# A second tile of K|V rows per sixteen supers fetched by SyncE, with Q and x read from one joint table

**Trace summary.** One profiled execution on the slowest core, in us unless ns is written; L12 is line 12 of the kernel. 1 busy time (PEld: TensorE's weight loads), 2 busy tenths in 40 slices (PEclk: granted clock), 3 DMA queues, 4 the chain that ended last, 5 costly groups with the idle time before them and its releaser, 6 DMA issues.

```text
span 2073.5 us, 39939 instructions
## 1 busy us (share of the span) xinstructions
PE 1531.4 (74%) x9945; PEld 1250.0 (60%) x9945; DVE 1028.7 (50%) x2276; ACT 427.8 (21%) x1154; POOL 1559.0 (75%) x1660
## 2 busy tenths in 40 slices
PE   6987867777777777777777686776777767667676
PEld 4666656566666555666555565665656656556565
DVE  6766654544545445445445444444444444444444
ACT  3332212221222212112112111111211111112111
POOL 7777777777777777777777777777777777777776
PEclk9998988877778888779878767668776777877876
DMA  8623333333333333333333333333333333333332
GB/s 184 151 75 102 107 91 95 97 90 93 94 95 94 95 89 96 94 89 101 89 94 95 89 88 91 92 89 88 89 93 89 88 89 93 90 88 88 95 89 64
DMA packets 246638, 197.25 MB, mean 95 GB/s; under 512 B 151527, under 2 KB 218683, under 8 KB 246397
## 3 DMA queue, kind: packets, MB, share of 16 engines
q0 software_dynamic: 52768, 105.55, 19.5%
q10 hardware_dynamic: 62584, 55.47, 9.1%
q1 hardware_dynamic: 131170, 35.08, 7.5%
HBM read 179.48 MB, written 16.42 MB: 94 GB/s over the span
## 4 chain that ended last, share of the span: by engine, by line
POOL 45%; issue 19%; PE 15%; ACTq 7%; DVE 6%; ACT 2%; DMA 2%; SPq 1%; POOLq 1%; DVEq 0%
POOL acc L469 34%; POOL kv L469 12%; ACTq L323 4%; PE wide L1183 2%; PE bank_pair L1074 2%; PE wide L1192 2%; PE bank_pair L1133 2%; ACTq L316 2%; PE bank_pair L1168 2%; DVE msg L913 2%; DMA out<-out_win 1%; PE wide L1193 1%; PE bank_pair L1071 1%; PE wide L1185 1%; DVE prod L896 1%
## 5 line engine op out<-in xcount | busy, mean ns | idle before, releaser
L469 POOL DMA_INDIRECT acc<-kv_table,idx_slot x1184 | 1117.5, 944 | 361.0 <-issue 356.1
L469 POOL DMA_INDIRECT kv<-kv_table,idx_slot x381 | 359.5, 944 | 116.2 <-issue 115.9
L1183 PE MATMUL wide<-msg,onehot 128*64 128x64 f32 x1664 | 169.6, 257 | 344.7 <-DVE msg L913 323.9
L1183 PEld LDWEIGHTS wide<-msg,onehot 128*64 128x64 f32 x1664 | 138.2, 164 | 388.2 <-issue 333.7
L1133 PE MATMUL bank_pair<-w_edge,attrT 128*128 128x128 f32 x1664 | 318.8, 350 | 0.0
L1133 PEld LDWEIGHTS bank_pair<-w_edge,attrT 128*128 128x128 f32 x1664 | 270.1, 246 | 64.0 <-issue 64.0
L933 DVE TENSOR_TENSOR out_win<-wide,x_win 128x64 f32<-128x64 f32 x207 | 46.5, 224 | 495.2 <-ACT carry L605 234.4
L1168 PE MATMUL bank_pair<-q_win,onehotT 128*128 128x128 f32 x1664 | 291.4, 334 | 0.0
L1168 PEld LDWEIGHTS bank_pair<-q_win,onehotT 128*128 128x128 f32 x1664 | 275.2, 250 | 0.0
L1130 PE MATMUL bank_pair<-b,ones 3*128 3x512 bf16 x208 | 97.5, 469 | 165.0 <-ACT attrT L585 155.5
L605 ACT COPY carry<-wide 64x64 f32<-64x64 f32 x414 | 85.3, 206 | 628.4 <-PE wide L1185 427.8
(11 more groups left out here) (116 smaller groups left out, 1466.4 us busy)
## 6 DMA issues: line engine op xcount, KB each, us to landing
attr<-in_edge_attr ACTq DMA_DIRECT2D x207, 256.0 KB
acc<-kv_table ACTq DMA_DIRECT2D x1536, 0.5 KB
acc<-kv_table,idx_slot POOLq DMA_INDIRECT x1188
q_win<-q_table SPq DMA_DIRECT2D x416, 16.0 KB
x_win<-in_x SPq DMA_DIRECT2D x416, 16.0 KB
out<-out_win SPq DMA_DIRECT2D x416, 16.0 KB
kv<-kv_table,idx_slot POOLq DMA_INDIRECT x381
kv_table<-kvq_out SPq DMA_DIRECT2D x10, 560.0 KB
```

The lines of the kernel that those rows point to most:

```text
L469: pool.indirect_dma_start(kv[k][:, t, :], None, kv_table, bass.IndirectOffsetOnAxis(idx_slot[k][:, t:t + 1], 0)).then_inc(kv_gathered[k], 16)
L1183: last = nc.tensor.matmul(win_ps[lower, :], onehot[k % HOT][:, g, 0, :], msg[k % 2][:, g, 0, :], start=g == 0, stop=first and g == G - 1)
```

**Timings so far.**

| | before |
|---|---|
| time, median of 3 runs | 2073.64 us (2073.13 to 2075.58) |
| the profiled execution: time, span | 2075.46 us, 2073.5 us |
| busy: TensorE, VectorE, ScalarE, GpSimd | 74%, 50%, 21%, 75% |
| chain that ended last: GpSimd's gathers, "issue" | 45%, 19% |
| first product of K with the edge features on VectorE (super 0) | 148.6 us |
| first gather into a slot, last one begun | 104.0 us, 2061.9 us |
| SyncE, issue of one store of half a window; of a pair of Q or x loads | 0.52 us; about 1.12 us |
| ScalarE's queue, load of ten row numbers to registers, median | 1.187 us |

**Reference program.**

```python
h = jnp.maximum(_layernorm(x, axis=-1), 0.0)
Qh, Kh, Vh = ((h @ W + b).reshape(n, H, D) for W, b in ((WQ, bQ), (WK, bK), (WV, bV)))
Eh = (edge_attr @ WE + bE).reshape(-1, H, D)
score = Kh[src] * Qh[dst] * inv_sqrt_d * Eh
score = jnp.exp(jnp.clip(score.sum(-1, keepdims=True), -5.0, 5.0))
msg = Vh[src] * score
out = x + jax.ops.segment_sum(msg, dst, num_segments=n)
```

**Patch.** Q and x now stand in one table with rows of 512 bytes. The Q half is stored by the prologue; the x half is copied from the input, HBM to HBM, in one transfer that SyncE issues behind the last stores of K, V and Q. A window of Q and of x is loaded by one transfer per half, into one of four buffers instead of two each, and the first windows wait for the copy. SyncE no longer waits for the Q matmul or for the window sum before it loads; it waits for what the store of its step waits for. It keeps the window positions in registers until the store four supers later. After the loads of a super it fetches ten rows of the last tile of slot 12, as ScalarE does for slot 14, and GpSimd leaves that tile out. The row numbers of the last sixteen supers have buffers of their own.

```diff
+ACT_SLOT, SP_SLOT, ROW_TILE = 14, 12, TILES - 1
+QX = 4
-    q_table = nc.dram_tensor("q_table", (N, F), FP32).ap()
+    qx_table = nc.dram_tensor("qx_table", (N, 2 * F), FP32).ap()
...
-            return [t for t in range(TILES) if k != ROW_SLOT or t != ROW_TILE]
+            return [t for t in range(TILES) if k not in (ACT_SLOT, SP_SLOT) or t != ROW_TILE]
...
+            sp.dma_start(qx_table[:, F:2 * F], x).then_inc(x_copied, 16)
+
+            def load_window(base, k):
                 for half in range(HALVES):
+                    rows = slice(half * WINDOW, (half + 1) * WINDOW)
+                    sp.dma_start(qx_win[k % QX][rows, half::HALVES - half, :],
+                                 qx_table[bass.ds(base[half], WINDOW), :].rearrange("n (a f) -> n a f", f=F)).then_inc(qx_loaded[k % QX], 16)
...
-            def loads(sup, k, store, first=False):
-                s = k % 2
-                if store:
-                    done = window_bases(sup - STORE_LAG)
-                    store_window(sup - STORE_LAG, s, 0, done[0], first)
-                base = window_bases(sup)
-                sp.wait_ge(qe_done, sup - 1)
-                load_q(base, s)
-                if store:
-                    store_window(sup - STORE_LAG, s, 1, done[1], first)
-                sp.wait_ge(win_added, sup - 1)
-                load_x(base, s)
+            def loads(sup, k, bases, first=False):
+
+                done = bases[k - STORE_LAG] if k - STORE_LAG in bases else window_bases(sup - STORE_LAG)
+                store_window(sup - STORE_LAG, k % 2, 0, done[0], first)
+                bases[k] = window_bases(sup)
+                load_window(bases[k], k)
+                store_window(sup - STORE_LAG, k % 2, 1, done[1], first)
+
+            def fetch(i, k, numbers=row_idx_sp):
+                if k >= ROW_TURNS:
+                    return
+                if k == 0:
+                    sp.wait_ge(sp_idx_loaded, 16 * i)
+                    sp.sem_inc(sp_fetch_begun, 1)
+                    sp.wait_ge(msg_done, UNROLL * (i - 1) + SP_SLOT + 1)
+                    sp.sem_inc(sp_fetch_begun, 1)
+                fetch_rows(sp, SP_SLOT, k, row_numbers(mybir.EngineType.SP, numbers, k), (0, ROWS), sp_rows_fetched)
...
+            sp.wait_ge(x_copied, 16)
             for s in range(2):
                 sp.wait_ge(q_stored[s], 32 * (NCHUNK // 2))
-            for s in range(2):
-                load_q(first_bases[s * HALVES:(s + 1) * HALVES], s)
-                load_x(first_bases[s * HALVES:(s + 1) * HALVES], s)
+            for k in range(QX):
+                load_window(first_bases[k], k)
...
                     for k in range(UNROLL):
-                        loads(UNROLL * i + k, k, True)
+                        loads(UNROLL * i + k, k, bases)
+                        fetch(i, k)
+                        if k == ROW_TURNS:
+                            load_row_idx(sp, (UNROLL * (i + 1) + SP_SLOT) * SUPER, row_idx_sp, sp_idx_loaded)
```

More of the change, by code:

```diff
@@ L73 @@
 HOT = 4
-ROW_SLOT, ROW_TILE = 14, TILES - 1
+ACT_SLOT, SP_SLOT, ROW_TILE = 14, 12, TILES - 1
 ROWS = 10
 ROW_TURNS = -(-P // ROWS)
+QX = 4
 NITER = NSUPER // UNROLL
@@ L148, in build @@
         row_base = sb("row_base", [GP, GQ])
-        x_win = [sb(f"x_win{k}", [P, F]) for k in range(2)]
         out_win = [sb(f"out_win{k}", [P, F]) for k in range(2)]
@@ L174, in build @@
                    8: 4 * RW, 9: 4 * RW + SLOT, 10: 5 * RW, 11: 5 * RW + SLOT}
-        row_idx = sb("row_idx", [1, P], I32)
+        row_idx, row_idx_sp, end_idx, end_idx_sp = (sb(n, [1, P], I32) for n in ("row_idx", "row_idx_sp", "end_idx", "end_idx_sp"))
         idx_slot = [sb(f"idx_slot{k}", [P, TILES], U32) for k in range(UNROLL)]
@@ L182, in build @@
         onehotT = [sb(f"onehotT{k}", [P, G, P]) for k in range(2)]
-        q_win = [sb(f"q_win{k}", [P, HALVES, F]) for k in range(2)]
+        qx_win = [sb(f"qx_win{k}", [P, HALVES + 1, F]) for k in range(QX)]
         prod = sb("prod", [P, TILES, F])
@@ L226, in build @@
         idx_turned, idx_kept, masked = sem("idx_turned"), sem("idx_kept"), sem("masked")
-        attr_loaded, q_loaded = sems("attr_loaded", 2), sems("q_loaded", 2)
+        attr_loaded, qx_loaded = sems("attr_loaded", 2), sems("qx_loaded", QX)
         gather_begun, kv_gathered = sem("gather_begun"), sems("kv_gathered", UNROLL)
@@ L231, in build @@
         row_idx_loaded, rows_fetched, fetch_begun = sem("row_idx_loaded"), sem("rows_fetched"), sem("fetch_begun")
+        end_idx_loaded, end_idx_sp_loaded = sem("end_idx_loaded"), sem("end_idx_sp_loaded")
+        sp_idx_loaded, sp_rows_fetched, sp_fetch_begun, x_copied = (sem(n) for n in ("sp_idx_loaded", "sp_rows_fetched", "sp_fetch_begun", "x_copied"))
         idx_staged, onehot_built, ke_done, keq_done = (sem(n) for n in ("idx_staged", "onehot_built", "ke_done", "keq_done"))
@@ L242, in build @@
         out_turned, out_added, out_stored = sem("out_turned"), sem("out_added"), sem("out_stored")
-        x_win_loaded, win_summed, win_added = sems("x_win_loaded", 2), sem("win_summed"), sem("win_added")
+        win_summed, win_added = sem("win_summed"), sem("win_added")
         row_numbered, base_kept, steps_made, shift_built, carried = (sem(n) for n in ("row_numbered", "base_kept", "steps_made", "shift_built", "carried"))
@@ L260, in any_outside @@
             return eng.value_load(scattered[0:1, 0:1], min_val=0, max_val=5 * P)
-        q_rows = kv[1][:].rearrange("p t f -> p (t f)")[:, 0:TILES * F].rearrange("p (t f) -> p t f", f=F)
+        qx_rows = kv[1][:]
         x_v = x.rearrange("(p t) f -> p (t f)", p=NP)
@@ L267, in build @@
         kv_v = kv_table.rearrange("(p t) f -> p t f", p=NP)
-        q_v = q_table[0:N, :].rearrange("(p t) f -> p t f", p=NP)
+        q_v = qx_table[:, 0:F].rearrange("(p t) f -> p t f", p=NP)
         def rows_at(c):
@@ L301, in looped_tiles, with load_row_idx, row_numbers, fetch_rows @@
         def looped_tiles(k):
-            return [t for t in range(TILES) if k != ROW_SLOT or t != ROW_TILE]
-        def load_row_idx(eng, first_edge):
+            return [t for t in range(TILES) if k not in (ACT_SLOT, SP_SLOT) or t != ROW_TILE]
+        def load_row_idx(eng, first_edge, numbers, loaded):
             rows = src[bass.ds(first_edge + GROUP, GROUP)].rearrange("(o p g) -> o p g", o=1, g=G)[:, :, G - 1]
             with nc.allow_non_contiguous_dma("the sources of one tile"):
[L307 to L315, removed]
+                eng.dma_start(numbers[:], rows).then_inc(loaded, 16)
+        def row_numbers(engine, numbers, k):
+            row = ROWS * k
             return nc.values_load_multi_w_load_instructions(
-                row_idx[:, row:min(row + ROWS, P)], engines=(engine,), min_val=0, max_val=N - 1,
+                numbers[:, row:min(row + ROWS, P)], engines=(engine,), min_val=0, max_val=N - 1,
                 skip_runtime_bounds_check_because="src holds row numbers of x")[1]
-        def fetch_rows(eng, k, nodes, part_of):
+        def fetch_rows(eng, slot, k, nodes, part_of, fetched):
             row = ROWS * k
             for r in range(part_of[0], min(part_of[1], len(nodes))):
-                eng.dma_start(kv[ROW_SLOT][row + r:row + r + 1, ROW_TILE, :], kv_table[bass.ds(nodes[r], 1), :]).then_inc(rows_fetched, 16)
+                eng.dma_start(kv[slot][row + r:row + r + 1, ROW_TILE, :], kv_table[bass.ds(nodes[r], 1), :]).then_inc(fetched, 16)
         block = ctx.enter_context(nc.Block())
@@ L360, in _ @@
                     sp.dma_start(q_v[a:b, c * CT:(c + 1) * CT, :], kvq_out[a:b, s, :, 2 * F:]).then_inc(q_stored[s], 16)
-            def load_q(base, s):
+            sp.dma_start(qx_table[:, F:2 * F], x).then_inc(x_copied, 16)
+            def load_window(base, k):
                 for half in range(HALVES):
[L365 to L370, removed]
+                    rows = slice(half * WINDOW, (half + 1) * WINDOW)
+                    sp.dma_start(qx_win[k % QX][rows, half::HALVES - half, :],
+                                 qx_table[bass.ds(base[half], WINDOW), :].rearrange("n (a f) -> n a f", f=F)).then_inc(qx_loaded[k % QX], 16)
             def window_bases(sup):
@@ L399, in _ @@
+            def fetch(i, k, numbers=row_idx_sp):
[7 more added lines that the diff above has]
+                fetch_rows(sp, SP_SLOT, k, row_numbers(mybir.EngineType.SP, numbers, k), (0, ROWS), sp_rows_fetched)
             sp.wait_ge(base_clamped, 1)
-            first_bases = [sp.value_load(base_i[0:1, g:g + 1], min_val=0, max_val=N - WINDOW) for g in range(2 * HALVES)]
+            sp.wait_ge(masked, QX)
@@ L401, in _ @@
+            first_bases = [window_bases(k) for k in range(QX)]
+            sp.wait_ge(x_copied, 16)
             for s in range(2):
                 sp.wait_ge(q_stored[s], 32 * (NCHUNK // 2))
-            for s in range(2):
-                load_q(first_bases[s * HALVES:(s + 1) * HALVES], s)
-                load_x(first_bases[s * HALVES:(s + 1) * HALVES], s)
```

(102 more changed lines are left out.)

**Effect.** New time over old: 0.9927, so faster.

The kernel after takes 2058.72 us (median of 4 runs, 2058.4 to 2060.14), the kernel before 2073.75 us on the same occasion (4 runs, 2073.13 to 2075.58): 15.0 us less, a ratio of 0.9927 with a 95% interval of 0.991 to 0.9945. The profiled execution took 2060.14 us and has a span of 2058.2 us.

The account below looks back on a forecast made before the run. GpSimd's unbroken gathers, 1.25 us each, were taken to bound the kernel; twelve fewer save 15.0 us and the added work lies beside that path: 2073.6 - 15.0 = 2058.6 us, range 2054 to 2068 us.

Parts of the forecast that it names:

- The prediction's sum: GpSimd's gathers: one taken from each of twelve loop turns at 1.25 us saves 15.0 us on the path setting the end.
- SyncE's new work fits into a super: SyncE's queue: ten row fetches at about 0.24 us, register load 1.2 us, small moves; about 4 us on 4.3, within 9.8.
- ease VectorE's waits on output stores early on: SyncE's loads of Q and x: losing two waits should ease these VectorE waits; no size given.
- The copy of x: Prologue, SyncE: starts near 97 us, takes 15 or 30 us, ends before super 0 is wanted at about 146 us.
- The slack in refilling a slot of gathered rows: GpSimd's slot reuse at first: some 10 us of slack, so a little delay of the copy costs nothing.
- The way to the other side: Copy at 122 ns a row takes 95 us, GpSimd stalls some 36 us, about 2095 us; slower by over 0.2%: 0.09.

**Why the prediction was right, and where a step missed.**

The main cause: GpSimd issues one gather of K|V rows after another from 104 us to the end at 1.25 us each, never idle for more than 0.3 us between two, and the change takes twelve away. The prediction's sum, 12 x 1.25 = 15.0 us, gives 2058.6 us; measured were 2058.72 us. With those twelve gathers left out and nothing else changed the kernel took 2058.95 us; with the joint table and its loads but all gathers kept it took 2073.98 us, against 2074.16 us of the kernel before, run beside it. So the gain belongs to the gathers alone.

The Trainium skill bears on this in "DMA: Bandwidth & Descriptors", section "Issuing engines are not separate DMA queues": starting DMAs from several engines saves only the time that the sequencers take to start them, as all run on the same sixteen DMA engines. The trace agrees: the DMA engines' busy share from 800 to 1200 us is 0.35 before and 0.36 after, and what was saved is 1.25 us of GpSimd for each gather.

The prediction said that SyncE's new work fits into a super, a step of 1,024 edges: 4 us of fetch on a step of 4.3 us, 8.3 us against the 9.8 us that GpSimd's gathers of a super take. The term was mis-sized. A step with a fetch of ten rows measured 9.9 us in the mean, 6.2 us of them the fetch and 3.7 us the stores and the window load. Ten single-row transfers with the moves between them took 3.8 to 4.3 us, about 0.4 us a row, where the prediction took the 0.24 us of one issue; the register load and what stands around it took some 2.2 us more, where the prediction had 1.6 us. Such a step leaves nothing of the 9.8 us. It fits over sixteen supers only, as three of them have no fetch: 145.3 us a turn, 9.1 us a super. The prediction did not count on these three, so that the work fits all the same was luck.

For the registers the Trainium skill, in "DMA: Bandwidth & Descriptors", section "Latency and other measured facts", has a floor of about 600 ns for a `tensor_load`. SyncE's loads of ten row numbers here took 0.54 us at the least, a little under that floor, and 0.97 us in the median; the measurement decides.

The prediction also said that the loads, losing two waits, should ease VectorE's waits on output stores early on. That step failed in the kernel as it is: those waits rose from 56.8 to 184.8 us. With the joint loads and no fetch on SyncE they were gone from the profile, so the loads do ease them; but the fetch fills SyncE's step to 9.9 us in thirteen supers of sixteen, and from 600 to 700 us the chain of work runs through SyncE. None of it reaches the end, as the consumers, at 9.0 us a super in the mean, still overtake the gathers, only later: VectorE first waits for rows after 1200 us instead of after 1100 us. The page of the kernel after gives SyncE 31% of the chain that ended last, and yet with the twelve gathers left out and no fetch on SyncE the kernel was no faster (2058.95 us): a share of the chain is not a gain.

What the prediction did not say is that the new loads from the joint table are a condition of the gain. With the fetch put on SyncE but Q and x loaded as before, the kernel took 2629.6 us in its one run: window sum, x load, fetch, two stores and the next window sum made one loop of 13.0 us, against 9.8 us for the gathers of a super.

The copy of x was said to take 15 to 30 us and to end in time. It took from 97.9 us to 121.2 us, when the first windows were loaded, and super 0's messages on VectorE began at 151.7 us, before at 152.7 us. The slack in refilling a slot of gathered rows, put at some 10 us, is shown by three copies in a row: super 0's messages began 20.8 us later and the first refill 10.1 us later, which makes 10.7 us of slack; GpSimd stalled once for 10.25 us, and the kernel took 2068.6 us. The way to the other side, a copy of 95 us, would have needed about four times the time that one copy took.

**What to carry to other kernels.**

Where one engine issues transfers back to back from the start to the end, the gain of moving some elsewhere is their number times its pace. First check on the trace that it never waits, and that its consumers wait for it at the end.

Before an engine takes work over, look for the waits that couple it to the loop. Write down its step as a loop, from what it waits for to what waits for it, and compare that with the pace; the sum of its issues alone would not have shown 13.0 us. Where the steps differ, compare a whole turn: here steps with a fetch took as long as the gathers of a super, and the three without one made the room.

Count a register-addressed transfer with the instructions around it, from the start of one to the start of the next in a timeline, not by the duration of its issue.

**What the runs showed of the hardware that was not expected.**

A copy from HBM to HBM of 12,500 rows of 256 bytes took SyncE 0.85 us to issue when it was alone, but a second and a third behind it held SyncE in the issue for 19.9 and 20.2 us. At 22.4 us a copy (an estimate, a third of the 67.1 us that the three took) the first would have ended at 120.3 us and the second at 142.7 us; SyncE was held until 118.7 and 138.9 us, so to within some 4 us of the end of the copy ahead. What holds the issue is not shown, but a large copy stopped the engine that issued the next one, where the program waits for no semaphore.

In 97 to 122 us, with the copy under way, the DMA engines were busy 0.83 of the time, before 0.30; GpSimd was busy 18.90 us of those 25 us, before 18.91 us. The pace at which GpSimd issues gathers did not feel the copy.
